# A transformer layer on one core: the order of ScalarE's work in each attention head, and K's projection ahead of Q's

### What does this kernel compute?

```python
def rms_norm(x, w):
    var = jnp.mean(x * x, axis=-1, keepdims=True)
    return w * x * jax.lax.rsqrt(var + 1e-6)

q = rms_norm(x @ Wq + bq, gq)          # (2, 512, 4096)
k = rms_norm(x @ Wk + bk, gk)
v = x @ Wv + bv
# split into 32 heads of 128
attn = softmax(einsum("bhqd,bhkd->bhqk", q, k) / sqrt(128))
a = einsum("bhqk,bhkd->bhqd", attn, v)
x = layernorm(x + merge_heads(a) @ Wo + bo)
gate, up = lora(x, gate_w, gate_a, gate_b), lora(x, up_w, up_a, up_b)
out = layernorm(x + lora(silu(gate) * up, down_w, down_a, down_b))
```

### What does the change do?

ScalarE's step of a head begins with the copies of the first two parts of the transposed probabilities. V's second half is copied after them, within the even step, and VectorE's remainder of it moves to after the second scaling of scores. K's rounded copy for the head after next moves to the end of the step before. GpSimd's remainder of K waits until the probabilities of the current head are normalised. TensorE's first weighted product waits for the first half of V alone, and the third for the second half.

In the projection each pair does K's two units first and then Q's. The last pair is taken out of the loops, K's sum of squares, root and reciprocal are made while the last Q unit is projected, and all four V products come after the first head's scores. Sums of squares of K and Q go to two banks and have a root each.

```diff
 
             def load_qk(b, p):
-                load_w(0, use0(b, "project") + p, wq_v[:, :, bass.ds(p * W2, W2)])
-                load_w(1, use1(b, "project") + p, wk_v[:, :, bass.ds(p * W2, W2)])
+                load_w(0, use0(b, "project") + p, wk_v[:, :, bass.ds(p * W2, W2)])
+                load_w(1, use1(b, "project") + p, wq_v[:, :, bass.ds(p * W2, W2)])
 
             def load_wo(b, p):
                 for i in range(2):
...
                 if b:
                     pool.memset(ones, 1.0).then_inc(ones_ready, 1)
                 pool.wait_ge(acc_zero, b + 1)
-                with pool.Fori(0, PAIRS) as p:
+                def add_square(p, u):
+                    unit = 4 * (b * PAIRS + p) + u
+                    pool.wait_ge(squared, unit + 1)
+                    pool.wait_ge(sq_added, unit + 2)
+                    acc = slots[:, 4 + u // 2, :]
+                    nc.gpsimd.tensor_tensor(acc, acc, slots[:, 6 + u % 2, :], ALU.add).then_inc(sq_added, 1)
+
+                with pool.Fori(0, PAIRS - 1) as p:
                     for u in range(4):
-                        unit = 4 * (b * PAIRS + p) + u
-                        pool.wait_ge(squared, unit + 1)
-                        pool.wait_ge(sq_added, unit + 2)
-                        acc = slots[:, 4 + u // 2, :]
-                        nc.gpsimd.tensor_tensor(acc, acc, slots[:, 6 + u % 2, :], ALU.add).then_inc(sq_added, 1)
+                        add_square(p, u)
 
                 def k_low(h, hh, e):
                     pool.wait_ge(qk_hi_ready, 2 * h + 1)
...
+                add_square(PAIRS - 1, 0)
                 k_low(h0, 0, 0)
-                k_low(h0 + 1, 1, 1)
-                pool.wait_ge(rms_step, 4 * b + 4)
+                for u in range(1, 4):
+                    add_square(PAIRS - 1, u)
+                pool.wait_ge(rms_step, 6 * b + 6)
                 for c in range(TC):
                     neg_maxima(h0, 0, c)
+                k_low(h0 + 1, 1, 1)
                 with pool.Fori(0, PAIRS - 1) as p:
                     for e in range(2):
                         hh = 2 * p + e
+                        pool.wait_ge(p_ready, TC * (h0 + hh + 1))
                         k_low(h0 + hh + 2, hh + 2, e)
                         for c in range(TC):
                             neg_maxima(h0 + hh + 1, 1 - e, c)
...
                 h0 = HEADS * b
 
                 wait_xT(act, b)
-                with act.Fori(0, PAIRS) as p:
+                def evict(p, u):
+                    unit = 4 * (b * PAIRS + p) + u
+                    hh = 2 * p + u % 2
+                    src = bank[4 + u][:, :]
+                    act.wait_ge(sq_added, unit + 1)
+                    act.wait_ge(proj_done, unit + 1)
+                    nc.scalar.activation(slots[:, 6 + u % 2, :], src, ACT.Square,
+                                         bias=(bk_c, bq_c)[u // 2][:, bass.ds(hh, 1)]).then_inc(squared, 1)
+                    if u < 2:
+                        nc.scalar.activation(ks[:, hh, :], src, ACT.Identity, bias=bk_c[:, bass.ds(hh, 1)])\
+                            .then_inc(proj_free, 1)
+                    else:
+                        nc.scalar.activation(qs[:, hh, :], src, ACT.Identity, bias=bqg[:, bass.ds(hh, 1)],
+                                             scale=gqk[:, bass.ds(hh, 1)]).then_inc(proj_free, 1)
+
+                with act.Fori(0, PAIRS - 1) as p:
                     for u in range(4):
-                        unit = 4 * (b * PAIRS + p) + u
-                        hh = 2 * p + u % 2
-                        src = bank[4 + u][:, :]
-                        act.wait_ge(sq_added, unit + 1)
-                        act.wait_ge(proj_done, unit + 1)
-                        nc.scalar.activation(slots[:, 6 + u % 2, :], src, ACT.Square,
-                                             bias=(bq_c, bk_c)[u // 2][:, bass.ds(hh, 1)]).then_inc(squared, 1)
-                        if u < 2:
-                            nc.scalar.activation(qs[:, hh, :], src, ACT.Identity, bias=bqg[:, bass.ds(hh, 1)],
-                                                 scale=gqk[:, bass.ds(hh, 1)]).then_inc(proj_free, 1)
-                        else:
-                            nc.scalar.activation(ks[:, hh, :], src, ACT.Identity, bias=bk_c[:, bass.ds(hh, 1)])\
-                                .then_inc(proj_free, 1)
+                        evict(p, u)
 
                 def qk_high(hh, e, i):
...
 
-                act.wait_ge(proj_free, 4 * PAIRS * (b + 1) + 4)
+                def rms_root(i):
+                    act.wait_ge(rms_sum, 2 * b + i + 1)
+                    act.wait_ge(eps_ready, 2)
+                    nc.scalar.activation(rms[:, TC * i:TC * (i + 1)], bank[(3, 4)[i]][:, 0:TC], ACT.Sqrt,
+                                         bias=eps[:, 0:1], scale=1.0 / INNER).then_inc(rms_step, 1)
+
+                act.wait_ge(proj_free, 4 * (PAIRS * (b + 1) - 1) + 4)
                 if b:
                     act.wait_ge(merged, TC * b)
-                for e in range(2):
-                    for i in range(2):
-                        qk_high(e, e, i)
-                act.wait_ge(rms_sum, b + 1)
-                act.wait_ge(eps_ready, 2)
-                nc.scalar.activation(rms[:, :], bank[3][:, 0:2 * TC], ACT.Sqrt, bias=eps[:, 0:1], scale=1.0 / INNER)\
-                    .then_inc(rms_step, 1)
-
-                nc.scalar.activation(carrier[:, 0:1], gk_c[:, 0:1], ACT.Exp)
-                v_high(PAIRS * b, 0)
+                qk_high(0, 0, 0)
+                evict(PAIRS - 1, 0)
+                qk_high(0, 0, 1)
+                evict(PAIRS - 1, 1)
+                qk_high(1, 1, 0)
+                evict(PAIRS - 1, 2)
+                rms_root(0)
+                evict(PAIRS - 1, 3)
                 act.wait_ge(rk_spread, b + 1)
                 nc.scalar.activation(rk_rows[:, :], bank[2][:, :], ACT.Copy).then_inc(rk_ready, 1)
+                rms_root(1)
+
+                nc.scalar.activation(table[:, :], gk_c[:, 0:1], ACT.Exp)
                 for c in range(TC):
                     exps(h0, 0, c)
-                v_high(PAIRS * b, 1)
+                v_high(PAIRS * b, 0)
+                qk_high(1, 1, 1)
+                qk_high(2, 0, 0)
 
                 def oT_high(hh, m, early=False):
                     nc.scalar.activation(oT_buffers(m, early)[0], qs[:, hh, :], ACT.Copy).then_inc(oT_hi_ready, 1)
 
-                def head_step(hh, e, last, next_pair=None):
+                def head_step(hh, e, last, pair, next_k=True):
 
                     h = h0 + hh
                     more = not (last and e)
-                    if not last:
-                        act.wait_ge(s_done, TC * (h + 1))
-                        qk_high(hh + 2, e, 0)
                     pT_high(h, 0)
                     pT_high(h, 1)
+                    if e == 0:
+                        v_high(pair, 1)
                     if last and not e:
 
                         act.wait_ge(v_done, 2 * PAIRS * (b + 1))
...
                         exps(h + 1, 1 - e, 1)
                     pT_high(h, 3)
-                    if next_pair is not None:
+                    if e and not last:
                         act.wait_ge(pT_used, TC * h + 4)
-                        v_high(next_pair, 0)
+                        v_high(pair + 1, 0)
                     if more:
                         exps(h + 1, 1 - e, 2)
                         exps(h + 1, 1 - e, 3)
                     if not last:
                         qk_high(hh + 2, e, 1)
                     store_o(h, e, hh)
+                    if next_k:
+                        act.wait_ge(s_done, TC * (h + 2))
+                        qk_high(hh + 3, 1 - e, 0)
                     if last and not e:
                         oT_high(2, 2, True)
                         oT_high(3, 3, True)
 
-                with act.Fori(0, PAIRS - 1) as p:
-                    head_step(2 * p, 0, False)
-                    head_step(2 * p + 1, 1, False, PAIRS * b + p + 1)
-                    v_high(PAIRS * b + p + 1, 1)
+                with act.Fori(0, PAIRS - 2) as p:
+                    for e in range(2):
+                        head_step(2 * p + e, e, False, PAIRS * b + p)
                 for e in range(2):
-                    head_step(HEADS - 2 + e, e, True)
+                    head_step(HEADS - 4 + e, e, False, PAIRS * (b + 1) - 2, e == 0)
+                for e in range(2):
+                    head_step(HEADS - 2 + e, e, True, PAIRS * (b + 1) - 1, False)
 
 
                 def oT_high_four(p):
...
-                dve.wait_ge(proj_done, 4 * PAIRS * (b + 1) - 2)
-                split_slab(0, use0(b, "attend"))
-
                 def q_low(h, hh, e):
                     dve.wait_ge(qk_hi_ready, 2 * h + 2)
                     nc.vector.tensor_tensor(qk_lo[e][:, 0, :], qs[:, hh, :], f(qk_hi[e][:, 0, :]), ALU.subtract)\
                         .then_inc(q_ready, 1)
 
                 q_low(h0, 0, 0)
```

(80 more changed lines are left out.)

### What did one profiled run look like?

How to read it: one execution, slowest core, us unless ns; L and a number is a source line. 1 busy time by engine, 2 the same in 40 slices (tenths; PEclk the granted TensorE clock), 3 DMA queues, 4 the chain that set the end, 5 groups by cost and what they waited for, 6 DMA issues and landing times.

```text
span 1413.8 us, 24700 instructions
## 1 busy us (share of the span) xinstructions
PE 1391.4 (98%) x7355; PEld 1177.6 (83%) x7355; DVE 980.5 (69%) x2194; ACT 782.7 (55%) x1479; POOL 569.7 (40%) x639
## 2 busy tenths in 40 slices
PE   8999999999999999999999999999999989999998
PEld 7888888888888888888888888888888878888886
DVE  5555568888888886675555688888888867554324
ACT  4444467777777762234444677777777622232222
POOL 4555543233333337645555432333233366322212
PEclk9999999999999999999999999999999999999999
DMA  4333310010011024333333100110110252412002
GB/s 136 99 94 96 97 31 17 29 30 30 15 30 30 15 75 142 103 119 104 89 104 89 30 25 20 30 30 15 30 30 15 79 166 89 162 36 65 12 0 90
DMA packets 74478, 88.12 MB, mean 62 GB/s; under 512 B 4977, under 2 KB 59969, under 8 KB 74449
## 3 DMA queue, kind: packets, MB, share of 16 engines
q1 hardware_dynamic: 73808, 85.66, 19.9%
q0 software_dynamic: 640, 2.10, 0.4%
HBM read 83.55 MB, written 4.19 MB: 62 GB/s over the span
## 4 chain that ended last, share of the span: by engine, by line
PE 88%; DVE 4%; issue 3%; ACT 2%; DMA 1%; ACTq 1%; SPq 0%; POOL 0%; DVEq 0%; POOLq 0%
PE bank L1056 23%; PE bank L1058 23%; PE bank L1057 23%; PE bank L1168 6%; PE bank L1148 4%; PE bank L1144 4%; PE bank L1143 4%; DVE pT_lo L899 2%; ACT pT_hi L563 1%; DMA w_stage<-wo 1%; ACT slots L557 0%; PE bank L1078 0%; DVE qk_hi L732 0%; DMA slots<-xT 0%; DVE w_lo L737 0%
## 5 line engine op out<-in xcount | busy, mean ns | idle before, releaser
L557 ACT ACTIVATE slots<-slots,neg_max,rq 128x512 f32<-128x512 f32 x256 | 208.6, 815 | 120.2 <-POOL neg_max L426 117.8
L415 POOL TENSOR_TENSOR slots<-slots 128x512 f32<-128x512 f32 x128 | 183.8, 1436 | 157.2 <-ACT slots L540 156.6
L899 DVE TENSOR_TENSOR pT_lo<-bank,pT_hi 128x512 fp32r<-128x512 f32 x256 | 176.0, 687 | 77.6 <-ACT pT_hi L563 77.6
L732 DVE CAST w_hi<-w_stage 128x512 fp32r<-128x512 f32 x224 | 100.3, 477 | 167.1 <-PE bank L1058 152.3
L1056 PE MATMUL bank<-xT_hi,w_hi 128*128 128x512 f32 x508 | 197.7, 389 | 0.5 <-DVE w_lo L737 0.5
L1058 PE MATMUL bank<-xT_hi,w_lo 128*128 128x512 f32 x508 | 197.6, 389 | 0.0
L1057 PE MATMUL bank<-xT_lo,w_hi 128*128 128x512 f32 x508 | 197.6, 389 | 0.0
L737 DVE TENSOR_TENSOR w_lo<-w_stage,w_hi 128x512 fp32r<-128x512 f32 x160 | 179.5, 1162 | 0.0
L881 DVE CUSTOM_DVE_ANT_0 slots<-bank,rk_rows 128x512 f32<-128x512 f32 x256 | 175.0, 685 | 0.0
L419 POOL TENSOR_TENSOR qk_lo<-ks,qk_hi 128x512 fp32r<-128x512 f32 x64 | 83.2, 1302 | 202.5 <-ACT qk_hi L551 202.5
L563 ACT ACTIVATE pT_hi<-bank 128x512 fp32r<-128x512 f32 x256 | 143.7, 588 | 33.7 <-PE bank L1168 33.4
(11 more groups left out here) (162 smaller groups left out, 3090.4 us busy)
## 6 DMA issues: line engine op xcount, KB each, us to landing
w_stage<-wq SPq DMA_DIRECT2D x32, 512.0 KB, 3.8
w_stage<-wk SPq DMA_DIRECT2D x32, 512.0 KB, 3.8
w_stage<-wv SPq DMA_DIRECT2D x32, 512.0 KB, 3.8
w_stage<-wo SPq DMA_DIRECT2D x32, 512.0 KB, 3.3
gu_stage<-gate_w SPq DMA_DIRECT2D x5, 512.0 KB, 4.0
gu_stage<-up_w SPq DMA_DIRECT2D x5, 512.0 KB, 5.0
wd<-down_w SPq DMA_DIRECT2D x1, 2560.0 KB, 12.6
slots<-xT SPq DMA_DIRECT2D x2, 1024.0 KB, 6.1
```

The source lines that it names most:

```text
L415: nc.gpsimd.tensor_tensor(acc, acc, slots[:, 6 + u % 2, :], ALU.add).then_inc(sq_added, 1)
L557: nc.scalar.activation(slots[:, s, :], slots[:, s, :], ACT.Exp, bias=neg_max[:, s:s + 1], scale=rq[:, c:c + 1], accum_out=row_sum[:, s:s + ...
L899: nc.vector.tensor_tensor(pT_lo[:, j % 2, :], bank[2 + j % 2][:, :], f(pT_hi[:, j % 2, :]), ALU.subtract).then_inc(pT_ready, 1)
```

### How fast was the old version?

| | |
|---|---|
| time, median of 3 runs | 1415.74 us |
| the profiled execution's own time | 1415.63 us |
| its span | 1413.8 us |
| PE (TensorE) busy | 1391.4 us, 98% of the span |
| DVE (VectorE) busy | 980.5 us, 69% |
| ACT (ScalarE) busy | 782.7 us, 55% |
| POOL (GpSimd) busy | 569.7 us, 40% |
| chain that ended last, by engine | PE 88%, DVE 4%, issue 3%, ACT 2%, DMA 1% |
| granted TensorE clock | 0.998 of full speed |

### What was expected?

The prediction took TensorE, busy 98% of the span, to bound the kernel. It summed 1415.7 - 9.7 (even steps) - 3.4 (turn from projection to attention) = 1402.6, forecast as 1403 us, range 1399 to 1410.

### Faster or slower?

New time over old: 0.9891, so faster.

The kernel after takes 1399.78 us (median of 4 runs, 1398.34 to 1401.08) against 1415.5 us before in the same comparison: a ratio of 0.9891, 95% interval 0.9874 to 0.9908. By the ratio that is 15.4 us less, between 13 and 18. The profiled execution took 1398.77 us.

What follows compares the result with a forecast made beforehand.

Steps and rivals of the forecast that it cites:

- the head of the even step: Attention, even head: two ScalarE copies and V's remainder delay pT_lo; 0.45 us a pair, 12.2 us, of which 9.7 forecast.
- VectorE's remainder of V: Even step: VectorE does it before pT_lo, delaying TensorE's weighted sum; 0.6 us, part of the 0.45 us a pair.
- in the odd head nothing stands ahead: Attention, odd head: no copies ahead of the transposed probabilities; step 10.18 us against 10.63 for the even one.
- the fifth taken off: Even step: V's remainder, 0.6 us, now amid VectorE's work, would cost part of the gain; 12.2 us becomes 9.7.
- way to slower: Even step bound by VectorE's chain, 0.6 us in 30 pairs, plus late-K-copy wait: about 1430 us; slower by over 0.2%: 0.05.
- The turn from projection to attention: Waits for K's scale (0.9 us) and first probabilities (0.6 us) both covered; about 1.7 us a batch, 3.4 us.
- The late K copy: Attention steps: a new wait for it, within the way to slower of about 1430 us; no size of its own.

### Why was the prediction right, and where its sum was off?

The time was forecast at 1403 us with a range of 1399 to 1410, and 1399.8 was measured: inside the range, near its lower end.

**The main cause is the head of the even step, as forecast.** A step is the work of one attention head, and heads go in pairs, even and odd. Before, ScalarE made two copies at the head of the even step one after the other, of V's second half and of the next K, ahead of the transposed probabilities that TensorE's next product with V needs (`pT_hi`, copied by ScalarE, and `pT_lo`, the remainder that VectorE makes from it). The even step took 10.63 us before and 10.17 after. With the two copies put back there, and the rest of the change left in, it took 10.62 us again and the kernel 1410.64 us, 10.9 us more than the kernel after. By the steps it is 0.44 us in each of 28 pairs (10.61 us on average before, 10.17 after), 12.3 us; 0.3 us in each sequence was given back in the last even step, which takes 11.40 us in place of 11.10 and where a wait for pT_lo is still listed. The delay came from ScalarE: the forecast also named VectorE's remainder of V, which stood ahead of pT_lo, but VectorE was idle for 0.36 us between the two, waiting for pT_hi.

**Finer than the prediction had it: either copy alone would have done no harm.** The prediction moved both and spoke of both as the cause. With V's copy and remainder alone put back at the head the kernel took 1399.7 us, with the K copy alone put back 1399.9 us, both equal to the kernel after. Alone, the K copy runs before the step's transposes are done, in time in which ScalarE is idle; alone, V's copy ends about when the first transposes do, and pT_lo is still 0.14 us early for its product. Only behind V's copy, which must wait for a TensorE product, does the K copy push the probabilities beyond that room. So one of the two moves would have brought the whole gain of the steps.

The trace of the kernel before held both cases already. The prediction said that in the odd head nothing stands ahead, but the K copy stands there as well (207.63), and ScalarE is idle for 0.54 us behind it; the odd step lasts 10.18 us all the same. In the last even step of a sequence V's copy stands ahead alone (509.54), and the weighted product (511.61) has no wait in brackets:

```profile
207.63 0.62 ACT L551 ACTIVATE qk_hi<-ks 128x512 fp32r x1
208.79 1.09 ACT L563 ACTIVATE pT_hi<-bank 128x512 fp32r<-128x512 f32 x2 [0.54 <-PE bank L1168]
...
509.54 0.60 ACT L568 ACTIVATE w_hi<-bank 128x512 fp32r<-128x512 f32 x1 [0.63 <-PE bank L1148]
...
511.61 0.47 PE L1056 MATMUL bank<-pT_hi,w_hi 128*128 128x512 f32 x1
```

**The step that failed is the fifth taken off.** The prediction took the gain of 27 x 0.45 = 12.2 us down to 9.7, because V's remainder would now lie in the middle of VectorE's work, with its results ending "about when TensorE wants them". In the ordinary even steps it cost nothing: the step with it is 10.17 us, and the kernel with V's copy and remainder at their old place was no faster (1399.7 us). Only the last even step of each sequence lost 0.3 us by it, 0.6 in all where 2.5 had been taken off. The doubt was about the right thing but had no number. VectorE had room there, and it can be read: the pT_lo behind V's remainder ended 0.24 us before its product started, the probabilities 0.3 us and the Q remainder 0.5 us before theirs. With a second remainder of 0.6 us added the even step grew by 0.52 us and the kernel to 1417.2 us, all of the gain and a little more. So VectorE's chain can bind the step, as the prediction's way to slower had it; one VectorE operation more was enough. Without the fifth the sum would have been 1400.1 us. That this lies so close to the measured time is in part luck: 28 pairs gained and not the 27 that were counted from the list of waits, one of which stood elsewhere, and the 0.6 us given back stands in no term.

**The turn from projection to attention was sized right.** Forecast were 3.4 us in two sequences; with the new turn and the old head of the step the kernel was 3.4 us faster than before by the ratio of their times (1.8 to 5.0). Both waits, 0.9 us for K's scale and 0.6 us for the first probabilities in each sequence, are gone from the trace, and the stretches that hold the turns are 1.7 and 1.8 us shorter there. The turn was not run alone piece by piece, so how much of it is K's earlier scale and how much V's products moved behind the scores is not shown.

**The late K copy made no new wait.** The prediction named this as part of its way to slower; no wait of the attention steps for K's remainder is listed in the kernel after.

### What carries over to other kernels?

Price a wait by comparing whole steps, with and without it, not by the idle time listed: here 26 listed waits of 4.2 us in all stood for some 12 us. On an engine that works in order, look for an operation that waits for something late and has ready work behind it: what matters is how much stands between that wait and the operation on the critical path, and taking away one of two may be as good as both. Before an operation is put into the middle of a chain, read its room as the gap between the next result's end and the start of its consumer, less the time that passes between the two when the consumer does wait (0.06 us here), since the engine's idle share does not show it.

### What did the runs show of the hardware that was not expected?

The 26 waits in even steps were listed with 0.16 us each on average, and these steps were 0.44 us longer than without the wait. In the kernel before, around one of them:

```profile
220.14 0.40 PE L1057 MATMUL bank<-qk_lo,qk_hi 128*128 128x512 f32 x1
220.37 0.40 PE L1058 MATMUL bank<-qk_hi,qk_lo 128*128 128x512 f32 x1
220.97 0.50 PE L1056 MATMUL bank<-pT_hi,w_hi 128*128 128x512 f32 x1 [0.20 <-DVE pT_lo L899]
221.30 0.40 PE L1057 MATMUL bank<-pT_lo,w_hi 128*128 128x512 f32 x1
```

Matmuls that follow each other at 0.23 us are recorded as 0.40 us long, so the first 0.17 us of a delay are hidden under the record of the matmul before it; and the matmul after a wait is recorded as 0.50 us long, with the next one 0.33 us behind it in place of 0.23. For the wait listed with 0.20 us these add up to 0.20 + 0.17 + 0.10 = 0.47 us, about what the step grew by. On these numbers a delay of TensorE of less than 0.17 us would show in no list of waits, only in the distance of the starts.
